# Conditioning vector in the constants, strips summed by TensorE, output tables on GpSimd, and the prefix in two halves

## The edit

The conditioning vector, 4 columns, and a column `pick` that is 1 in every 32nd row come with the small constants, whose load grows by 5 columns. The load of `cond`, 128 x 128 numbers, is gone, and ScalarE spreads the 4 columns to 32 each. The A1 strips are computed in one piece and ahead of the prefix transposes; their copy stands between ScalarE's two normalizations of the prefix. Where the strips were turned and then reduced by VectorE, four products with `pick` leave the sums as columns in PSUM. The bias of A1 is added by ScalarE as it evicts each column. The prefix is turned into half banks, evicted and multiplied with B two tiles at a time, tiles 2 and 3 first. The output tables, which ScalarE and VectorE made, are made by GpSimd, in six operations on the coarse grid and six of full width. VectorE's S1 columns move ahead of the far half of the prefix tables, and the gate's columns ahead of the first rotation.

```diff
-            sp.dma_start(cond[:], cond_in).then_inc(cond_loaded, 16)
+            copy(cond[:], small[:, SM_T:SM_T + KD].unsqueeze(2).to_broadcast([P, KD, STRIP])).then_inc(cond_spread, 1)

+            first = small[:, SM_BIAS + A1 * KD:SM_BIAS + (A1 + 1) * KD]
+            nc.gpsimd.tensor_scalar(first, first, 1.0, None, ALU.add, ALU.bypass).then_inc(a1_bias_ready, 1)
...
+            side(mul(as_grid(out_c[:]), coarse(3), fine(2)))
+            side(mul(as_grid(part_c[:]), coarse(4), fine(1)))
+            side(mul(as_grid(out_s[:]), coarse(4), fine(2)))
+            then(mul(as_grid(part_s[:]), coarse(3), fine(1)))
+            side(sub(out_c[:], out_c[:], part_c[:]))
+            then(add(out_s[:], out_s[:], part_s[:]))
+            nc.gpsimd.memset(c(36), 0.0).then_inc(out_table_ready, 1)

-            def turn_rows(to, done):
+            def sum_rows(to, done):
                 for k in range(KD):
-                    last = nc.tensor.transpose(bank[to][:, tile(k)], ff_rows[:, tile(k)], unit)
+                    last = nc.tensor.matmul(bank[to][:, k:k + 1], ff_rows[:, tile(k)], pick, start=True, stop=True)
                 last.then_inc(done, 1)

-            pe.wait_ge(cond_loaded, 16)
+            pe.wait_ge(cond_spread, 1)
+            mod_rows(A1, A1_BANKS[0], a1_rows_done)
             for n, i in enumerate(PRE_ON_VECTOR):
                 pe.wait_ge(pre_late_normed, n + 1)
-                turn(pre_bank, prefix, i, pre_turned)
-            for n in range(2):
-                a1_rows(n)
-            pe.wait_ge(pre_normed, 1)
-            turn(pre_bank, prefix, 0, pre_turned)
-            a1_turn(0)
-            pe.wait_ge(pre_normed, 2)
-            for k in range(KD):
-                nc.tensor.transpose(pre_bank(k)[:, tile(1)], prefix[:, 1, tile(k)], unit).then_inc(pre_last_turned, 1)
-            a1_turn(1)
+                turn_prefix(i)
+            pe.wait_ge(a1_rows_copied, 1)
+            sum_rows(A1_BANKS[1], a1_cols_done)
+            for i in range(PRE_ON_VECTOR.start):
+                pe.wait_ge(pre_normed, i + 1)
+                turn_prefix(i)
             pe.wait_ge(b_loaded, 16)
-            for k in range(KD):
-                pre_b_products(k)
+            for n, h in enumerate(PRE_ORDER):
+                for k in range(KD):
+                    pre_b_products(n, h, k)

             for i in range(PRE_ON_VECTOR.start):
+                if i == 1:
+                    act.wait_ge(a1_rows_done, 1)
+                    copy(ff_rows[:], bank[A1_BANKS[0]][:]).then_inc(a1_rows_copied, 1)
                 normalize(prefix, prefix, i, TILES + i).then_inc(pre_normed, 1)
-            for k in range(KD):
-                act.wait_ge(pre_last_turned, k + 1)
-                act.wait_ge(a1_ready, k // 2 + 1)
-                scaled(pre_u[:, k], pre_bank(k)[:], param(A1, k)).then_inc(pre_u_ready, 1)
+            for n, h in enumerate(PRE_ORDER):
+                act.wait_ge(pre_turned, (n + 1) * HTILES)
+                for k in range(KD):
+                    if n == 0:
+                        affine(param(A1, k), bank[A1_BANKS[1]][:, k:k + 1], 1.0,
+                               small[:, SM_BIAS + A1 * KD + k:SM_BIAS + A1 * KD + k + 1]).then_inc(a1_ready, 1)
+                        act.wait_ge(a1_ready, k + 1)
+                    scaled(pre_u[:, k, half(h)], pre_turned_chunk(h, k), param(A1, k)).then_inc(pre_u_ready, 1)
...
-            scaled(part_c[:], sin[:], GAIN_IM).then_inc(gain_scaled, 1)
-            scaled(part_s[:], cos[:], GAIN_IM).then_inc(gain_scaled, 1)

-            a1_sums(0)
...
-            a1_sums(1)
...
+            add(params(S1), s1_cols, bias(S1)).then_inc(s1_ready, 1)
+            add(u1[:, :, HTOK], s1_cols, bias(S1)).then_inc(s1_ready, 1)
...
-            strip_sums(S1, S1_BANKS[1])
...
-                    side(stt(out_c[:], cos[:], GAIN_RE, part_c[:], ALU.mult, ALU.subtract))
-                    stt(out_s[:], sin[:], GAIN_RE, part_s[:], ALU.mult, ALU.add).then_inc(out_table_ready, 1)
...
+            dve.wait_ge(gate_cols_done, 1)
+            then(add(dcol[:, 0:KD], bank[GATE_BANKS[1]][:, 0:KD], bias(GA)))
+            mul(dcol[:, KD:2 * KD], dcol[:, 0:KD], d_col).then_inc(skip_ready, 1)
             rotate_real(0)
-            dve.wait_ge(gate_cols_turned, 1)
-            strip_sums(GA, GATE_BANKS[1])
-            then(add(dcol[:, 0:KD], mods(GA), bias(GA)))
-            mul(dcol[:, KD:2 * KD], dcol[:, 0:KD], d_col).then_inc(skip_ready, 1)
```

More of the change, by code:

```diff
@@ L100, with build @@
 CONST_EXP, CONST_ROUND, CONST_MINUS_ROUND, CONST_POWER = 0, 7, 8, 9
-SMALLS = SM_CONST + len(CONSTS)
-def build(nc, gate_row, x_in, prefix_in, cond_in, cond_row_in, small_in, mod_in, rows_in, b_in, c_in, w1_in, w2_in, out):
+SM_T = SM_CONST + len(CONSTS)
+SM_PICK = SM_T + KD
+SMALLS = SM_PICK + 1
+def build(nc, gate_row, x_in, prefix_in, cond_row_in, small_in, mod_in, rows_in, b_in, c_in, w1_in, w2_in, out):
     with ExitStack() as ctx:
@@ L170, in build @@
         state = sb("state", [P, 16])
-        col = sb("col", [P, 36])
+        col = sb("col", [P, 37])
         col_i = sb("col_i", [P, 2], I32)
@@ L177, in build @@
         bank = [ctx.enter_context(nc.psum_tensor(f"bank{m}", [P, TOK], F32)) for m in range(8)]
-        small_loaded, cond_loaded, cond_row_loaded, b2_loaded = (
-            sem(n) for n in ("small_loaded", "cond_loaded", "cond_row_loaded", "b2_loaded"))
+        small_loaded, cond_spread, cond_row_loaded, b2_loaded = (
+            sem(n) for n in ("small_loaded", "cond_spread", "cond_row_loaded", "b2_loaded"))
         prefix_loaded = [sem(f"prefix_loaded{i}") for i in range(TILES)]
@@ L183, in build @@
         mod_loaded = [sem(f"mod_loaded{c}") for c in range(MODS)]
[L184 to L189, removed]
+        a1_rows_done, a1_rows_copied, a1_cols_done = (
+            sem(n) for n in ("a1_rows_done", "a1_rows_copied", "a1_cols_done"))
+        s1_rows_done, s1_rows_copied, s1_cols_done = (
+            sem(n) for n in ("s1_rows_done", "s1_rows_copied", "s1_cols_done"))
+        gate_rows_done, gate_rows_copied, gate_cols_done = (
+            sem(n) for n in ("gate_rows_done", "gate_rows_copied", "gate_cols_done"))
         ff_gate_loaded = [sem(f"ff_gate_loaded{n}") for n in range(2)]
@@ L206, in build @@
             sem(n) for n in ("near_table_ready", "far_products_ready", "prefix_table_ready", "table_sums_ready"))
-        ff_bias_ready = sem("ff_bias_ready")
-        gain_ready, gain_scaled, out_table_ready = (
-            sem(n) for n in ("gain_ready", "gain_scaled", "out_table_ready"))
+        ff_bias_ready, a1_bias_ready = sem("ff_bias_ready"), sem("a1_bias_ready")
+        out_table_ready = sem("out_table_ready")
         own_rstd_ready, pre_rstd_ready = sem("own_rstd_ready"), sem("pre_rstd_ready")
@@ L213, in build @@
             sem(n) for n in ("x_normed", "x_late_normed", "x_turned", "u1_ready"))
-        pre_normed, pre_late_normed, pre_turned, pre_last_turned, pre_u_ready = (
-            sem(n) for n in ("pre_normed", "pre_late_normed", "pre_turned", "pre_last_turned", "pre_u_ready"))
+        pre_normed, pre_late_normed, pre_turned, pre_u_ready = (
+            sem(n) for n in ("pre_normed", "pre_late_normed", "pre_turned", "pre_u_ready"))
         mod_dve = sem("mod_dve")
@@ L283, in build @@
         BEFORE_DATA = 56
-        A1_BANKS, S1_BANKS, GATE_BANKS = ((0, 1), (2, 3)), (6, 7), (6, 7)
+        A1_BANKS, S1_BANKS, GATE_BANKS = (0, 1), (6, 7), (6, 7)
+        PRE_TURN, PRE_ORDER = (2, 6), (1, 0)
         PRE_ON_VECTOR, X_ON_VECTOR, X_ON_SCALAR = range(HTILES, TILES), range(HTILES), range(HTILES, TILES)
@@ L305, in u1_half, with pre_turned_chunk @@
             return u1[:, k, start:start + HTOK + extra]
-        def pre_bank(k):
-            return bank[KD + k]
+        def pre_turned_chunk(h, k):
+            return bank[PRE_TURN[h] + k // 2][:, (k % 2) * HTOK:(k % 2 + 1) * HTOK]
         def tile_bank(i):
@@ L390, in _ @@
             sp.dma_start(w1_raw[0][:, :, P:TOK], w1_in[0, :, :, P:TOK]).then_inc(w1_loaded[0], 16)
-            sp.wait_ge(a1_rows_done, 2)
+            sp.wait_ge(a1_rows_done, 1)
             load_w2(0)
@@ L505, in _ @@
             side(nc.gpsimd.tensor_scalar(GAIN_RE, c(13), INVERSE, 2.0, ALU.mult, ALU.mult))
-            nc.gpsimd.tensor_scalar(GAIN_IM, c(15), INVERSE, 2.0, ALU.mult, ALU.mult).then_inc(gain_ready, 1)
+            then(nc.gpsimd.tensor_scalar(GAIN_IM, c(15), INVERSE, 2.0, ALU.mult, ALU.mult))
+            coarse_sin, coarse_cos = grid[:, 1, 0:COARSE], grid[:, 2, 0:COARSE]
+            gain_cos, gain_sin = grid[:, 3, 0:COARSE], grid[:, 4, 0:COARSE]
+            side(nc.gpsimd.tensor_scalar(gain_cos, coarse_cos, GAIN_RE, None, ALU.mult, ALU.bypass))
+            side(nc.gpsimd.tensor_scalar(grid[:, 0, 0:COARSE], coarse_sin, GAIN_IM, None, ALU.mult, ALU.bypass))
+            side(nc.gpsimd.tensor_scalar(gain_sin, coarse_sin, GAIN_RE, None, ALU.mult, ALU.bypass))
```

(100 more changed lines are left out.)

## The computation

```python
mod = t @ Wm + bm                                   # t: one row of 512 for each sequence
shift_a, scale_a, gate_a, shift_ff, scale_ff, gate_ff = split(mod, 6)
y_mod = _ln(y) * (1 + scale_a[:, None]) + shift_a[:, None]
a_y = _s5(y_mod, ...)                               # complex diagonal recurrence, 128 states, length 1024
y = y + gate_a[:, None] * a_y
scale_c, shift_c = split(t @ Wc + bc, 2)
y_norm = _ln(y) * (1 + scale_c[:, None]) + shift_c[:, None]
y_mod = y_norm * (1 + scale_ff[:, None]) + shift_ff[:, None]
h = gelu(y_mod @ W1 + b1)                           # 512 -> 2048
return y + gate_ff[:, None] * (h @ W2 + b2)         # 2048 -> 512
```

## Where the time went without the edit

| What | Before |
|---|---|
| Median of 2 runs | 148.63 us (148.6 to 148.66) |
| The profiled execution: its time, and its span on the slowest core | 148.9 us, 147.1 us |
| Spans of the 8 cores | 145.8 to 147.1 us |
| TensorE matmul busy | 138.6 us, 94% of the span |
| VectorE, ScalarE, GpSimd busy | 98.2, 71.7, 42.6 us |
| Chain that ended last | PE 52%, DMA 17%, SyncE's queue 13%, VectorE 10% |

### Profiler output for the unedited kernel

The page is one execution under the profiler, slowest core; times in us unless marked ns, Lnnn a source line. Parts: engine busy times, 40 slices in busy tenths (PEclk is TensorE's granted clock), DMA queues, the critical chain, the costliest instruction groups (busy, mean ns, idle before and its releaser), DMA issues.

```text
span 147.1 us, 2342 instructions; the slowest of 8 cores (145.8 to 147.1 us)
## 1 busy us (share of the span) xinstructions
PE 138.6 (94%) x830; PEld 112.1 (76%) x830; DVE 98.2 (67%) x268; ACT 71.7 (49%) x155; POOL 42.6 (29%) x72
## 2 busy tenths in 40 slices
PE   1998899999998999999999999999999999999991
PEld 1995543688325989883998998888899889889981
DVE  1879898989987799999699577243222117671292
ACT  4097707979315887743275586431232322533400
POOL 3271493400303496453036430000000049500000
PEclk9999999999999999999999999999999999999999
DMA  6899999999999998795470000000000330011004
GB/s 126 222 287 336 334 340 360 325 295 310 341 357 316 334 319 231 229 261 163 91 190 3 4 0 0 0 0 4 0 0 1 31 40 4 2 71 71 0 0 143
DMA packets 6539, 22.59 MB, mean 154 GB/s; under 512 B 768, under 2 KB 2304, under 8 KB 4736
## 3 DMA queue, kind: packets, MB, share of 16 engines
q1 hardware_dynamic: 6384, 22.32, 50.2%
q10 hardware_dynamic: 144, 0.13, 0.3%
HBM read 21.40 MB, written 1.05 MB: 153 GB/s over the span
## 4 chain that ended last, share of the span: by engine, by line
PE 52%; DMA 17%; SPq 13%; DVE 10%; ACT 3%; issue 2%; ACTq 0%; DVEq 0%
DMA w_raw<-h_w 17%; PE bank L736 9%; PE bank L737 8%; PE bank L551 8%; PE bank L552 8%; PE bank L745 8%; PE bank L553 8%; SPq L366 8%; DVE w_lo L997 3%; DVE z L997 2%; SPq L382 2%; DVE gated_raw L997 2%; DVE z L1242 2%; DVE h_lo L997 1%; PE bank L694 1%
## 5 line engine op out<-in xcount | busy, mean ns | idle before, releaser
L997 DVE TENSOR_TENSOR h_lo<-bank,h_hi 128x256 fp32r<-128x256 f32 (+1 forms) x28 | 12.3, 440 | 33.9 <-ACT h_hi L824 33.8
L455 POOL TENSOR_TENSOR w_lo<-w_raw,w_hi 128x512 fp32r<-128x512 f32 x16 | 21.9, 1378 | 38.4 <-ACT w_hi L824 29.5
L736 PE MATMUL bank<-u_hi,w_hi 128*128 128x256 f32 (+1 forms) x120 | 31.9, 296 | 0.5 <-ACT u_hi L830 0.4
L737 PE MATMUL bank<-u_hi,w_lo 128*128 128x256 f32 (+1 forms) x120 | 31.1, 290 | 0.0
L736 PEld LDWEIGHTS bank<-u_hi,w_hi 128*128 128x128 f32 x120 | 22.8, 190 | 3.1 <-issue 1.0
L737 PEld LDWEIGHTS bank<-u_hi,w_lo 128*128 128x128 f32 x120 | 22.9, 190 | 1.4 <-issue 0.2
L551 PE MATMUL bank<-w_hi,h_hi 128*128 128x512 f32 x60 | 23.7, 394 | 0.0
L552 PE MATMUL bank<-w_lo,h_hi 128*128 128x512 f32 x60 | 23.6, 394 | 0.0
L958 ACT ACTIVATE bank<-bank,small 128x256 f32<-128x256 f32 (+1 forms) x30 | 13.8, 461 | 20.0 <-PE bank L745 20.0
L553 PE MATMUL bank<-w_hi,h_lo 128*128 128x512 f32 x60 | 23.3, 389 | 0.0
L824 ACT ACTIVATE h_hi<-bank 128x256 fp32r<-128x256 f32 (+1 forms) x28 | 11.2, 400 | 24.8 <-PE bank L553 24.7
(11 more groups left out here) (176 smaller groups left out, 197.1 us busy)
## 6 DMA issues: line engine op xcount, KB each, us to landing
mod_w<-h_mod SPq DMA_DIRECT2D x7, 1024.0 KB, 18.2
w_raw<-h_w SPq DMA_DIRECT2D x7, 1024.0 KB, 20.1
prefix<-h_prefix SPq DMA_DIRECT2D x4, 256.0 KB, 5.5
x<-h_x SPq DMA_DIRECT2D x4, 256.0 KB, 10.4
w_raw<-h_w SPq DMA_DIRECT2D x1, 768.0 KB, 21.8
out_y<-x SPq DMA_DIRECT2D x3, 256.0 KB, 2.0
b_raw<-h_b SPq DMA_DIRECT2D x1, 512.0 KB, 9.8
c_nat<-h_c SPq DMA_DIRECT2D x1, 512.0 KB, 16.0
```

The lines of the kernel that those rows point to most:

```text
L455: return nc.gpsimd.tensor_tensor(o, a, b, ALU.subtract)
L736: nc.tensor.matmul(hidden(step), w1_hi[g][:, k, part], u_hi[:, k, tokens(step)], start=(j == 0), stop=False)
L737: nc.tensor.matmul(hidden(step), w1_lo[g][:, k, part], u_hi[:, k, tokens(step)], start=False, stop=False)
L997: return nc.vector.tensor_tensor(o, a, b, op)
```

## Expected

Compute and the load queue were taken to meet at the feed-forward input; compute gains 1.2 to 1.5 us, but W2 only 0.2 to 0.5 us, so 148.63 less about 0.3 gives 148.3 us, between 147.5 and 148.8.

## Timing with the edit

The changed kernel takes 150.21 us, the kernel before 148.63 us. One of its eleven runs, in which two of the eight cores were granted 0.84 of the clock, took 165.71 us and is not in the comparison.

What follows compares the result with a forecast made beforehand.

Steps and rivals of the forecast that it cites:

- TensorE's four narrow sums replace full transposes: Strip sums on TensorE: narrow sums in place of transposes, counted within the 1.2 to 1.5 us gained up to the C products.
- The prefix's eviction would begin about 1 us earlier: Prefix: eviction, starting at 15.93 us after all four tiles are turned, can begin about 1 us earlier in halves.
- VectorE's relief is worth 1.2 to 1.5 us on the strand up to the C products: Compute up to the C products: VectorE loses output tables and strip sums, part of a gain put at 1.2 to 1.5 us.
- The loads and the compute end within 0.1 us of each other: Start of the feed-forward part: W2 loads with conversion and compute finish within 0.1 us, so both must be shortened.
- the load came 0.2 to 0.5 us earlier: Load queue: with a 64 KB load removed, W2 lands 0.2 to 0.5 us earlier; remaining compute gain becomes waiting.
- From there on TensorE is full and the change touches nothing.: From the first feed-forward product on: TensorE is full, so the change has no effect there.
- The way to the other side: Strongest contrary case: TensorE gaps ahead of 16 us, no prefix gain, GpSimd's wide operations late for VectorE; 149.2 us.

## Looking back

### Why the prediction was wrong

The prediction was 148.3 us, a slight gain, with a range of 147.5 to 148.8; the time is 150.21 us, outside the range and to the other side. The main cause is that TensorE's stream ahead of the feed-forward part, for which everything behind it waits, became longer: 0.45 us for summing the strips of S1 with one-column products and 0.37 us for the gate's, and 0.43 us because the S1 rows (the strips that TensorE computes for S1) stood too late for its remaining work to cover ScalarE's copy of them. These are 1.25 of the 1.37 us by which the way from the first prefix product to the first C product grew, from 20.38 to 21.75 us. With the transposes put back at the two places and the S1 rows one product earlier the kernel was level with the one before, ratio 1.0021 (0.9993 to 1.0050), everything else of the change still in it. A smaller part, 0.4 us of 1.5 us of span, arose later, where VectorE and GpSimd held each other up.

- **"TensorE's four narrow sums replace full transposes", counted as a gain.** This is the step that failed. A transpose of 128 columns is one instruction, a product in this data type is two, and each instruction took 0.11 us at 128 columns and at one column alike. So four transposes took 0.44 us and four one-column products 0.89 us. The trace of the kernel before already showed the half of it: its fp32 products stand in the timeline with two instructions for each call in the code, its transposes with one. The Trainium skill, "TensorE: Matmul & The Clock Gate", section "LDWEIGHTS (loading the stationary operand)", has the time of a weight load go by its columns, which here are 128 in both; by that rule a narrow product saves nothing in its load, and the trace agrees that it does not, though the loads are not alike (0.19 us for each of the eight, 0.14 us for each of the four). In the kernel before, the one-column products alone made it slower by a ratio of 1.0127 (1.0080 to 1.0174). In the spans of the cores that is 1.1 us, near the 0.9 us that the two sums cost over the transposes at the clock of that run; the rest of the time lies outside the spans, and its cause is open.
- **The prefix's eviction would begin about 1 us earlier.** The A1 rows did start 0.89 us earlier in the mean of the cores, but the first prefix product only 0.23 us. The transposes of two prefix tiles, which had filled TensorE's wait for the A1 weights, now stand behind the A1 rows and ahead of their sum: 1.06 us of rows, 1.02 us of transposes, 0.79 us of sum, in one chain. That sum is of one-column products too, 0.37 us longer than four transposes (0.81 us from its start to the next step, in place of 0.44). The gain was moved, not made.
- **VectorE's relief is worth 1.2 to 1.5 us on the strand up to the C products.** This is the second step that failed: VectorE had slack on that strand already. In the kernel before, its rotation of the own tokens waited 0.43 to 0.57 us for TensorE's products with B, and the first C product came 4.76 us after that step, in both kernels and on every core. So work taken off VectorE ahead of it only made its waits longer: it stood idle 1.99 us and 1.49 us in front of the very sums that TensorE now makes. The strand grew by 1.14 us.
- **The S1 rows.** The prediction put their place in TensorE's stream at nothing and did not look at what covers ScalarE's copy. Behind them stood one full product of 0.9 us, and after the change half of one; moving them one product forward, alone, brought 0.43 us back on cores at the full clock, and the time fell from 165.57 to 165.10 us.
- **The loads and the compute end within 0.1 us of each other.** That held on core 5, the one that the page shows; on core 7 the W2 group was later still and held the input up by some 0.5 us, and on the other six cores its conversion was done 0.3 us or more before the input could start. In the changed kernel the conversion waited for the load on none of the eight cores and started at 45.2 to 46.3 us, when ScalarE was free. Whether the load came 0.2 to 0.5 us earlier, as predicted, these starts do not show, and it was beside the point as soon as compute came later.
- **"From there on TensorE is full and the change touches nothing."** Nearly: 0.4 us of 1.5 us arose there. VectorE's 1024-element product took 1.2 to 3.2 us depending on where it fell against a GpSimd operation of 2.4 us, and from some 2.2 us on TensorE's stream behind it became longer: the stretch from the feed-forward input to its last product was 96.5 us with a short product and up to 97.6 us with one of 3.2 us, 96.62 us in the mean of the cores before and 97.06 us after. With GpSimd's operation cut in two it was 96.5 us on each of the four cores at the full clock. The Trainium skill, "SBUF — State Buffer", section "SBUF: two separate sides", calls the port pair that the two engines share an exclusive lock held for a whole instruction, where VectorE's has two inputs in SBUF and GpSimd's reads SBUF, as here; by that rule VectorE's product would begin in truth only when GpSimd's operation ends, and the trace agrees: it ended 3.5 to 3.6 us after the start of GpSimd's pair on 15 of 16 cores, which is one operation of 2.4 us and its own 1.1 to 1.2 us. Why the changed kernel met this on more cores is open: where GpSimd starts depends on a load that landed between 117.6 and 121 us.
- **The way to the other side** named gaps on TensorE ahead of 16 us, a prefix that gains nothing, and GpSimd's tables coming late, for 149.2 us. The first two came near: on three cores TensorE waited 1.4 to 1.6 us for the A1 weights, which before it had at most 0.3 us to wait for behind the prefix transposes, and the prefix gained 0.23 us. The tables were in time, done at 31.1 us where VectorE wanted them at 36.2 us. The 1.37 us lost behind the first prefix product were in none of its terms.

### What to carry to other kernels

On a TensorE that is never idle, count instructions, not columns: a fp32 product costs two slots of 0.11 us each even with one column to stream, and to take work from an engine that waits for TensorE (VectorE here, 0.43 us or more) to put it there is a loss. When products are cut in halves, look again at what was placed "one product before the end": the filler behind it is halved too. And before two strands are called level, look at all cores; the slowest core's page may show a wait that six others do not have.

### What was not expected of the hardware

- One and the same VectorE product of 128 x 1024 elements took from 1.22 to 3.35 us, by where GpSimd's operation of 2.4 us stood; with GpSimd's operations of half the width it stayed at 2.34 us or less. At the full clock it cost TensorE's stream time from some 2.2 us on, at the granted clock of 0.81 only beyond 2.8 us.
- On the chips of the experiments the granted clock fell to 0.81 at 20 to 24 us and stayed, on four to eight cores of each trace; the time went from 148.6 to 165.4 us for the kernel before. At that clock four transposes took 0.55 us and a narrow sum 0.98 us, in place of 0.44 and 0.89 us.
